# Attention of a macaron block: two key tiles in 32 get their exponentials on VectorE and GpSimd, the rest in chunks of four and two units

**Profile.** How to read it: one execution, slowest core, us unless ns; L and a number is a source line. 1 busy time by engine, 2 the same in 40 slices (tenths; PEclk the granted TensorE clock), 3 DMA queues, 4 the chain that set the end, 5 groups by cost and what they waited for, 6 DMA issues and landing times. The chain is left out here.

```text
span 3161.5 us, 56863 instructions
## 1 busy us (share of the span) xinstructions
PE 2800.4 (89%) x16841; PEld 1042.8 (33%) x16844; DVE 906.2 (29%) x2489; ACT 2348.9 (74%) x2877; POOL 640.6 (20%) x810
## 2 busy tenths in 40 slices
PE   4599989969999999999999999999999964899974
PEld 4288845511111111111111111111111153588642
DVE  5754458711001001001001011010010057544354
ACT  2544435579999999999999999999999913544400
POOL 0455557320000000000000000000000001555477
PEclk9999999989999999999999999999999975799987
DMA  6355555410010010010010010010000026345644
GB/s 186 106 156 156 153 126 147 129 33 4 3 23 4 3 24 4 3 23 4 3 24 4 3 23 4 3 24 3 3 4 2 3 89 180 108 156 154 131 131 127
DMA packets 132019, 195.03 MB, mean 62 GB/s; under 512 B 22364, under 2 KB 99324, under 8 KB 130428
## 3 DMA queue, kind: packets, MB, share of 16 engines
q1 hardware_dynamic: 104188, 117.00, 13.1%
q0 software_dynamic: 27648, 75.53, 9.7%
HBM read 124.85 MB, written 67.50 MB: 61 GB/s over the span
## 5 line engine op out<-in xcount | busy, mean ns | idle before, releaser
L1534 ACT ACTIVATE probs<-psS 128x1536 f32<-128x1536 f32 (+1 forms) x1376 | 1852.0, 1453 | 10.8 <-PE psS L1486 6.0
L1506 PE MATMUL psO<-probs,values 128*32 128x512 f32 x8192 | 1095.0, 607 | 0.4 <-ACT probs L1534 0.4
L1486 PE MATMUL psS<-WE 51*128 51x512 f16 x4096 | 825.5, 385 | 101.8 <-ACT probs L1534 88.4
L1486 PEld LDWEIGHTS psS<-WE 51*128 51x128 f16 x4096 | 151.4, 93 | 1131.6 <-ACT probs L1534 1113.3
L1556 DVE COPY sums<-psO 128x512 f32<-128x512 f32 x32 | 22.1, 691 | 1683.5 <-PE psO L1506 1683.5
L342 POOL MEMSET slot_token<- 128x4 int32 x2 | 0.2, 101 | 1906.9 <-POOLq L60 1900.0
L597 POOL DMA_INDIRECT xg<-xn_d,index x320 | 304.8, 953 | 220.3 <-issue 137.3
L621 PE MATMUL psH<-WE,xgt 128*128 x1280 | 340.8, 389 | 0.0
L1506 PEld LDWEIGHTS psO<-probs,values 128*32 128x32 f32 x8192 | 161.3, 108 | 437.6 <-issue 425.1
L685 ACT ACTIVATE gate<-psH 128x128 f32<-128x128 f32 x320 | 88.7, 277 | 246.6 <-PE psH L621 246.6
L621 PEld LDWEIGHTS psH<-WE,xgt 128*128 128x128 f32 x1280 | 219.7, 192 | 26.7 <-issue 1.9
(11 more groups left out here) (221 smaller groups left out, 1980.3 us busy)
## 6 DMA issues: line engine op xcount, KB each, us to landing
pair_d<-ob SPq DMA_DIRECT2D x320, 128.0 KB, 1.9
WE<-part_d SPq DMA_DIRECT2D x84, 128.0 KB
xn_d<-ws SPq DMA_DIRECT2D x64, 128.0 KB, 1.7
WE<-in_W SPq DMA_DIRECT2D x2, 4096.0 KB, 23.3
part_d<-raw SPq DMA_DIRECT2D x32, 256.0 KB, 2.8
xg<-xn_d,index POOLq DMA_INDIRECT x320, 2.8
RA<-in_x SPq DMA_DIRECT2D x8, 512.0 KB, 7.6
head_d<-sums SPq DMA_DIRECT2D x128, 32.0 KB, 1.6
```

The costliest lines, as they stand in the source:

```text
L1486: last = pe.matmul(psS[m % 2][:, (u - first[m]) * BLK:(u - first[m] + 1) * BLK], K[r][rows, kt * P:(kt + 1) * P], Q[r][rows, at:at + BLK], ...
L1506: last = pe.matmul(psO[q % 2][32 * j:32 * (j + 1), :], values[:, r, j % 2, kt, :], probs[:, m % RING, at:at + BLK], start=(kt == 0), stop= ...
L1534: act.activation(probs[:, m % RING, 0:n], psS[m % 2][:, 0:n], ACT.Exp, scale=SCALE).then_inc(sem("exped"), 1)
```

**Starting point.**

- time, median of 3 runs: 3167.47 us (3163.43 to 3169.04)
- profiled execution, its own time: 3163.19 us
- its span: 3161.5 us
- TensorE matmul busy: 2800.4 us (89%)
- ScalarE busy: 2348.9 us (74%)
- VectorE busy: 906.2 us (29%)
- GpSimd busy: 640.6 us (20%)

**Task.**

```python
scale = 1.0 / jnp.sqrt(HD)                       # HD = 16
scores = jnp.einsum('bhqe,bhke->bhqk', q, k) * scale
attn = jax.nn.softmax(scores, axis=-1)           # 16 heads x 4096 queries x 4096 keys, float32
out = jnp.einsum('bhqk,bhke->bhqe', attn, v)
```

**Patch.** Of a group's 32 key tiles the last two, 30 and 31, are *diverted*: their eight units are scored one by one (`divert`) into the psO buffer that the group does not use, and VectorE reads each out scaled, in units of powers of two (`read`). It then rounds to an integer (`rounded`), takes the remainder (`rest`), and evaluates a polynomial of fifth degree by one operation of the form (a + c) * b per term (`first`, three `middle`, `ending`), in halves of 1024 columns; GpSimd makes the power of two from the rounded number (`power`, 2048 columns in an instruction), and `ending` multiplies with it. The polynomial lacks its leading coefficient, LEAD; the values of these two tiles are multiplied by it instead.

The other 30 tiles, 120 units, go to ScalarE in chunks of four and two in turn, 40 chunks in a group: psS has one buffer of four units and one of two, probs has four buffers of four units and two of two. `step` writes out TensorE's queue by twelve units, ten steps (p) in a group: four times scores of a chunk (i = 0 to 3), with a tile weighed behind i = 0, 1 and 2; behind i = 3 of p = 1 and p = 8 the diverted tiles 31 (of the group before) and 30 are weighed; behind i = 1 and i = 3 of p = 2 to 5 one diverted unit is scored. Tile 29 of a group is weighed at the head of the next. VectorE's copy, reciprocals (now in two halves), spreading and product lie between the reads of the next group's first four diverted units. Filling values of later pairs moves from VectorE to GpSimd.

```diff
+    DIVERTED = 2
+    KEPT = KT - DIVERTED
+    DUNITS = 4 * DIVERTED
+    STEPS = KEPT // 3
+    SIZE = (4, 2)
+    RING = (4, 2)
+    CHUNKS = 4 * STEPS
+    BODY = BOTH * CHUNKS
+    ORDER = (29, 0, 1, 2, 3, 4, 31, 5, 6, 7, 8, 9, 10, 11, 12, 13, 14, 15, 16, 17, 18, 19, 20, 21, 22, 23, 24, 25, 30, 26, 27, 28)
+    LATE = (29, 31)
+    POLY = ((0, 0), (1, 0), (2, 0), (3, 0), (4, 0), (0, 1), (5, 0), (1, 1), (2, 1), (3, 1), (4, 1), (5, 1))
+    CREDIT = KT
...
+    def weighed(g, kt):
+
+        return (g + (kt in LATE)) * KT + ORDER.index(kt) + 1 + CREDIT
...
+        part = [sb(f"part{x}", [P, 4 * BLK], F32, c) for x in range(DIVERTED)]
+        series = [sb("series0", [P, 4 * BLK], F32, c)[:, :], series_room]
+        inverse = part[1][:, 0:BLK]
+        wide = [RB[:, n * SIZE[0] * BLK:(n + 1) * SIZE[0] * BLK] for n in range(RING[0])]
+        power = [room[:, x * 4 * BLK:(x + 1) * 4 * BLK] for x in range(DIVERTED)]
+        narrow = [sb("narrow0", [P, SIZE[1] * BLK], F32, c)[:, :], room[:, 8 * BLK:10 * BLK]]
+        probs = [wide, narrow]
+        psS = [pb(f"psS{i}", [P, SIZE[i] * BLK], F32, c) for i in range(2)]
...
+                def body(r2, last):
+                    for g in range(BOTH):
+                        for x in range(DIVERTED):
+                            pool.wait_ge(sem("poly"), r2 * (BOTH * 2 * len(POLY)) + polynomial(g, 0, x, 1))
+                            carried(pool, sem("seen_pool"))
+                            pool.tensor_scalar(power[x].bitcast(I32), series[x], MAGIC - 127.0, 2.0 ** 23,
+                                               ALU.subtract, ALU.mult).then_inc(sem("powered"), 1)
+                        if g % QG == QG - 1 and not last:
+                            r = g // QG
+                            pool.wait_ge(sem("pv"), r2 * (BOTH * KT) + weighed(g, 31))
+                            carried(pool, sem("seen_pool"))
+                            for n in range(2):
+                                head = bass.ds((r2 * 4 + (2 * r + 4 + n)) * HD, HD)
+                                pool.tensor_copy(values[:, r, n, :, HD:], V[:, :, head]).then_inc(sem("filled"), 1)
...
+                def scores(r2, m):
+                    g, i = m // CHUNKS, m % CHUNKS
...
+                    if m >= 2:
+                        pe.wait_ge(sem("exped"), r2 * BODY + (m - 1))
+                    for n in range(SIZE[i % 2]):
+                        last = score(psS[i % 2][:, n * BLK:(n + 1) * BLK], g, 6 * (i // 2) + SIZE[0] * (i % 2) + n)
                     last.then_inc(sem("scored"), 1)
...
+                def divert(r2, g, d):
+                    if d == 0:
+                        pe.wait_ge(sem("o_out"), r2 * BOTH + (g + 1))
+                    else:
+                        pe.wait_ge(sem("d_read"), r2 * (BOTH * DUNITS) + (g * DUNITS + d + 1))
+                    score(psO[(g + 1) % 2][:, :], g, 4 * KEPT + d).then_inc(sem("d_scored"), 1)
+
+                def weigh(r2, g, kt):
+                    r = g // QG % 2
                     if kt == 0:
-                        pe.wait_ge(sem("o_out"), r2 * (2 * QG) + (r * QG + q + 1))
-                        if q == 0:
-                            pe.wait_ge(sem("filled"), r2 * 2 + (r + 1))
-                    pe.wait_ge(sem("exped"), r2 * CHUNKS + (place(4 * k + 3)[0] + 1))
+                        pe.wait_ge(sem("d_read"), r2 * (BOTH * DUNITS) + (g * DUNITS + 1))
...
+                    if kt < KEPT:
+                        pe.wait_ge(sem("exped"), r2 * BODY + (g * CHUNKS + chunk(4 * kt + 3)[0] + 1))
+                    else:
+                        pe.wait_ge(sem("d_exped"), r2 * (BOTH * 2 * DIVERTED) + (g * 2 * DIVERTED + 2 * (kt - KEPT) + 2))
...
+                        if kt < KEPT:
+                            m, at = chunk(4 * kt + j)
+                            weights = probs[m % 2][(g * (CHUNKS // 2) + m // 2) % RING[m % 2]][:, at:at + BLK]
+                        else:
+                            weights = series[kt - KEPT][:, j * BLK:(j + 1) * BLK]
+                        last = pe.matmul(psO[g % 2][32 * j:32 * (j + 1), :], values[:, r, j % 2, kt, :], weights,
+                                         start=(kt == 0), stop=(kt == KT - 1))
                     last.then_inc(sem("pv"), 1)
...
+                def step(r2, s, last):
+                    g, p = s // STEPS, s % STEPS
+                    for i in range(4):
+                        m = 4 * s + i + 2
+                        if m < BODY or not last:
+                            scores(r2, m)
+                        if i < 3:
+                            if p >= 1 or i >= 1:
+                                weigh(r2, g, 3 * p - 1 + i)
+                            elif g >= 1:
+                                weigh(r2, g - 1, 29)
+                            else:
+                                pe.sem_inc(sem("pv"), 1)
+                        elif p == 1:
+                            if g >= 1:
+                                weigh(r2, g - 1, 31)
+                            else:
+                                pe.sem_inc(sem("pv"), 1)
+                        elif p == 8:
+                            weigh(r2, g, 30)
+                        if i % 2 == 1 and 2 <= p <= 5:
+                            divert(r2, g, 2 * (p - 2) + i // 2)
+
...
+                    for s in range(2, BOTH * STEPS + (0 if last else 2)):
+                        step(r2, s, last)
+                    if last:
+                        for kt in LATE:
+                            weigh(r2, BOTH - 1, kt)
...
+                    for m in range(BODY):
+                        g, i, side = m // CHUNKS, m % CHUNKS // 2, m % 2
+                        act.wait_ge(sem("scored"), r2 * BODY + (m + 1))
+                        before = (g * (CHUNKS // 2) + i) - RING[side]
+                        bg, bi = before // (CHUNKS // 2), before % (CHUNKS // 2)
+                        user = (6 * bi + (SIZE[0] - 1 if side == 0 else 5)) // 4
+                        act.wait_ge(sem("pv"), r2 * (BOTH * KT) + weighed(bg, user))
+                        act.activation(probs[side][(g * (CHUNKS // 2) + i) % RING[side]], psS[side][:, :], ACT.Exp,
+                                       scale=SCALE).then_inc(sem("exped"), 1)
...
+                def read(r2, g, d):
+                    v.wait_ge(sem("d_scored"), r2 * (BOTH * DUNITS) + (g * DUNITS + d + 1))
+                    v.tensor_scalar(part[d // 4][:, d % 4 * BLK:(d % 4 + 1) * BLK], psO[(g + 1) % 2][:, :], SCALE * LOG2E, -127.0,
+                                    ALU.mult, ALU.max).then_inc(sem("d_read"), 1)
...
+                def rounded(r2, g, x, h):
+                    w = slice(h * HALF, (h + 1) * HALF)
+                    v.wait_ge(sem("d_read"), r2 * (BOTH * DUNITS) + (g * DUNITS + 4 * x + 2 * h + 3))
+                    v.tensor_scalar(series[x][:, w], part[x][:, w], MAGIC, None, ALU.add).then_inc(sem("poly"), 1)
...
+                def rest(r2, g, x, h):
+                    w = slice(h * HALF, (h + 1) * HALF)
+                    after(r2, g, 0, x, h)
+                    v.scalar_tensor_tensor(part[x][:, w], series[x][:, w], MAGIC, part[x][:, w], ALU.subtract, ALU.subtract)\
+                     .then_inc(sem("poly"), 1)
...
+                def first(r2, g, x, h):
+                    w = slice(h * HALF, (h + 1) * HALF)
+                    after(r2, g, 1, x, h)
+                    v.wait_ge(sem("powered"), r2 * (BOTH * DIVERTED) + (g * DIVERTED + x + 1))
+                    v.scalar_tensor_tensor(series[x][:, w], part[x][:, w], TERMS[4], part[x][:, w], ALU.add, ALU.mult)\
+                     .then_inc(sem("poly"), 1)
...
+                    after(r2, g, n - 1, x, h)
+                    v.scalar_tensor_tensor(series[x][:, w], series[x][:, w], TERMS[6 - n], part[x][:, w], ALU.add, ALU.mult)\
+                     .then_inc(sem("poly"), 1)
...
+                    after(r2, g, 5, x, h)
+                    v.scalar_tensor_tensor(series[x][:, w], series[x][:, w], TERMS[0], power[x][:, w], ALU.add, ALU.mult)\
+                     .then_inc(sem("d_exped"), 1)
...
+                def exponentials(r2, g):
+                    for h in range(2):
+                        rounded(r2, g, 0, h)
+                    read(r2, g, 4)
+                    rest(r2, g, 0, 0)
+                    read(r2, g, 5)
+                    rest(r2, g, 0, 1)
+                    read(r2, g, 6)
+                    first(r2, g, 0, 0)
+                    read(r2, g, 7)
+                    first(r2, g, 0, 1)
+                    for n in (3, 4):
+                        for h in range(2):
+                            middle(r2, g, n, 0, h)
+                    for h in range(2):
+                        rounded(r2, g, 1, h)
+                    for h in range(2):
+                        middle(r2, g, 5, 0, h)
+                    for h in range(2):
+                        ending(r2, g, 0, h)
+                    for h in range(2):
```

(76 more changed lines are left out.)

79 lines of the change are left out of this document (34 added, 45 removed).

**Predicted.** It took ScalarE as the bound, with TensorE's lateness adding 1.3 us a group. Gains of 1.5 us in each of 32 groups, 48, less 4.5 for the ends gave 43.5 us; forecast median 3124 us, range 3080 to 3168.

**Effect.** Faster: a run takes 1.2% less time than it did.

The changed kernel takes 3129.7 us (median; 3127.0 to 3131.3), the kernel before 3167.6: a ratio of 0.9882, interval 0.9864 to 0.9899, 38 us less. The forecast was 3124 in a range from 3080 to 3168. The profiled executions differ less, by 31.8 us of span (3161.46 against 3129.64): the one of before, at 3163.19 us, lies at the lower end of its kernel's runs, and the one of after, at 3131.34, is the slowest of four. Up to the last copy of attention the change saves 33.4 us, behind it 1.6 are lost. First the page, which answers to the earlier trace rows: busy times and the slices.

A forecast was written before the change was run, and what follows sets the result against it.

The forecast's parts named there:

- ScalarE's price: ScalarE's activations: 1.76 us per chunk of four, 0.90 per chunk of two, 53.2 us a group, 4.9 less than before.
- The closed loop and TensorE's order: Refilling the four-unit buffer takes 2.65 of 2.66 us, no slack; TensorE's queue makes some pairs 2.83 or 3.06.
- tile 30 in time: VectorE's work on diverted tile 30: ready at 46.2 us of the group, wanted at 49.6, 3.4 us to spare.
- GpSimd's power: GpSimd's power-of-two instruction over 2048 columns, without a measured row: taken at 3.5 us.
- The bound of 10.2: Highest estimate for GpSimd's power, from sixteen one-tensor operations of 128 columns; by itself even 10.2 us fits.
- The ends: Last group's uncovered tile 31 adds 3 to 4 us, extra fills at the start 0 to 1; 4.5 taken in all.
- The sum: Group gains of 48 us less 4.5 for the ends: 43.5 us, from the profiled 3163.2 to 3119.7.
- The slower rival: GpSimd's power shuts VectorE out; slower from 4.3 us of power, 3207 us at 4.9, 3546 at 10.2; chance 0.14.
- P: Length of GpSimd's power in the slower rival; loss a group (P - 3.8) + (P - 3.4) us.
- the 1.9 it had to spare: VectorE's read following the `rest` behind tile 30's power: 1.9 us of room before it is late.

The follow-up runs named there:

- e5: e4 with the tile weighed at i = 1 of steps 1 to 9 weighed over only 32 of its 512 queries: 3049 us in one run.
- e6: The changed kernel with both edits, diverted scores at i = 2 and 3 and powers of two on VectorE: 3090.9 us, ratio 0.9757.
- e2: The changed kernel with the diverted score of i = 1 (steps 2 to 5) moved to i = 2, before its tile: 3124.2 us, ratio 0.9854.
- e3: The changed kernel with chunks of three and three units instead of four and two: 3130.2 us, ratio 0.9874.
- e4: The changed kernel with the powers of two taken by VectorE, in halves of 1024 columns, instead of GpSimd: 3123.9 us, ratio 0.9855.

**Why the prediction was right, point by point.**

- *ScalarE's price* (1.76 and 0.90 us, 53.2 a group): measured 1.76 and 0.90. The Trainium skill's rule ("ScalarE: Activation LUTs", "What ACT_TABLE_LOAD costs"), 1.80 and 0.95 by the estimate made from it, was not borne out.
- *The closed loop and TensorE's order* (pairs of 2.66, 2.83 and 3.06, a group of 56.55 in the loop and 56.16 behind it): measured 2.68, 2.83 and 3.05 in the loop, 56.35 and 56.11. e5 tests the second tile and e6, with e2, the diverted score; that there is no slack in the closed loop no run tests by itself, since e3 met tile 31. That the written-out group fits so well is luck: its pairs are 2.75 and 2.97, shorter than forecast, which makes 55.71 without tile 31 (e4), and tile 31, late by 0.4, made up for it.
- *VectorE* (1.15, 0.73 and 0.72 us, tile 30 in time): operations on two tensors start 1.14 us apart, and reads, in which the forecast had 0.72, are followed after 0.60. TensorE never waits for tile 30.
- *GpSimd's power*, taken at 3.5 us: this term was mis-sized. It is 7.09 where GpSimd starts first and 13.57 behind VectorE's run. The bound of 10.2 held for tile 30 but not for tile 31, whose 6 us to spare it used up.
- *The ends*, 3 to 4 us for the last group: that is where the mis-sized term came out, 13.3, since nothing covers tile 31 there. The start was forecast at 0 to 1 and gained 1.9.
- *The joints of the loop* were no term of the sum, though the trace of before held them. They and the other irregular groups took 8.6 us more in the profiled execution; by the medians some 6.
- The sum: forecast 48 - 4.5 = 43.5; profiled 53.3 + 2.0 - 13.3 - 8.6 - 1.6 = 31.8. The looped groups were 0.2 us better than said (5 us), which hid part of the misses. By the medians the gain was 38, 6 more than in these two executions.
- *The slower rival* said that GpSimd shuts VectorE out for P. With P = 7.1 its formula gives a loss of 3.3 + 3.7 = 7.0 us a group and a time near 3350. What happened is the reverse for tile 31: GpSimd waited for VectorE's run, and tile 31 had just room enough in the loop; behind the loop it was late by 0.4 us. For tile 30 VectorE lost 2.1 us once, close to the 1.9 it had to spare. The "Key points" of "GPSIMD Engine Reference" in the Trainium skill, that the two contend where VectorE has two inputs in SBUF, agree with the trace; who waits that section does not say. The Trainium skill's rate of 1.03 cycles an element, on the same page under "Elementwise — side-by-side cycle accounting", makes 1.8 us by my estimate, a quarter of the 7.09 measured.

**What to carry to other kernels.**

Two engines that each have time to spare can still bound each other: write down the closed loop of one buffer, release to refill to next release, and compare it with the pace wanted; where they are equal, every piece of work that can stand in front of the refill costs its full length. Read the start-to-start times, for lateness behind pipelined activations shows as busy time. And when a repair gives a fifth of its forecast, look for the next wait before dropping it: here two edits worth 5.5 and 5.8 us gave 39 together.

**What the runs showed of the hardware that I had not expected.**

GpSimd and VectorE hold each other up when VectorE's operations have two inputs in SBUF, but not for whole instructions. GpSimd seems to have got nothing done during six such operations in a row (6.6 us), for what was left of its own behind them, 6.95 us, is nearly its full 7.09. It did not get in between two of them. The other way round, the one `rest` that came while GpSimd ran ended 5.6 us into GpSimd's 7.09 whenever it had started: 2.26 us in it took 3.31 us, 2.17 in 3.40, in e2 1.97 in 3.60, and 0.32 in, behind a joint, 5.26. The next one, issued 6.1 us in, took its usual 1.21, so that GpSimd's last 1.0 us held nobody up. VectorE's reads from PSUM beside it kept their 0.69 us. GpSimd needs 7.09 us for 2048 columns of an operation that VectorE does in two of 0.69.
